# Layer 0's output projection: from filler in the last head pair to the norm and gate stage

**Profile.** One profiled execution on the slowest core, in us unless ns is written; L12 is line 12 of the kernel. 1 busy time (PEld: TensorE's weight loads), 2 busy tenths in 40 slices (PEclk: granted clock), 3 DMA queues, 4 the chain that ended last, 5 costly groups with the idle time before them and its releaser, 6 DMA issues.

```text
span 3683.8 us, 58225 instructions; the slowest of 8 cores (3642.6 to 3683.8 us)
## 1 busy us (share of the span) xinstructions
PE 3248.9 (88%) x22764; PEld 1326.7 (36%) x22764; DVE 2350.0 (64%) x4106; ACT 1953.0 (53%) x2295; POOL 35.8 (1%) x71
## 2 busy tenths in 40 slices
PE   1889989999989999978738999799999899999896
PEld 1333334444443333322323333444444433332223
DVE  2667577544657777757636665865446677777465
ACT  1688753000249899972126887520002599899611
POOL 0000000000000000000000000000000000000000
PEclk9999989999999999998869999899999999999777
DMA  6011014220000110033370000152200011101233
GB/s 147 10 28 28 25 33 83 51 46 1 1 14 22 34 29 22 19 57 68 81 182 19 26 27 22 30 92 42 46 1 1 17 27 32 26 25 26 45 66 120
DMA packets 78471, 153.79 MB, mean 42 GB/s; under 512 B 45138, under 2 KB 45266, under 8 KB 73844
## 3 DMA queue, kind: packets, MB, share of 16 engines
q0 software_dynamic: 8880, 78.79, 12.1%
q1 hardware_dynamic: 69316, 71.28, 6.4%
HBM read 209.94 MB, written 17.30 MB: 62 GB/s over the span
## 4 chain that ended last, share of the span: by engine, by line
PE 61%; DVE 16%; DMA 9%; ACT 8%; issue 4%; SPq 2%; DVEq 0%; ACTq 0%
PE ps L928 21%; PE ps L656 11%; PE ps L747 9%; PE ps L796 9%; ACT pool L1221 5%; DMA z<-pool 3%; DVE pool L1493 3%; DMA pool<-row_sums 3%; SPq L170 2%; PE ps L774 2%; PE ps L654 2%; DMA row_sums<-z 2%; PE ps L1016 2%; PE ps L645 2%; DVE pool L1510 1%
## 5 line engine op out<-in xcount | busy, mean ns | idle before, releaser
L1221 ACT ACTIVATE pool<-ps,negc 128x1024 bf16<-128x1024 f32 (+3 forms) x1664 | 1659.1, 1071 | 300.2 <-DVE pool L1493 130.4
L928 PE MATMUL ps<-pool 128*128 128x512 bf16 x4096 | 908.2, 382 | 12.1 <-DVE xres L1668 12.1
L656 PE MATMUL ps<-pool 128*64 128x512 bf16 (+1 forms) x5992 | 760.9, 343 | 10.1 <-DVE pool L1443 5.1
L747 PE MATMUL ps<-pool 64*128 64x512 bf16 (+3 forms) x3328 | 637.5, 380 | 105.7 <-ACT pool L1221 91.6
L1493 DVE TENSOR_TENSOR pool<-pool 128x1024 bf16<-128x1024 bf16 x960 | 654.6, 684 | 67.5 <-ACT pool L1221 39.1
L796 PE MATMUL ps<-pool 128*64 128x512 bf16 (+3 forms) x3328 | 661.9, 394 | 2.0 <-DVE pool L1501 1.5
L1668 DVE SCALAR_TENSOR_TENSOR xres<-ps,w,xres 128x512 f32<-128x512 f32 x512 | 378.8, 749 | 386.5 <-PE ps L928 386.4
L928 PEld LDWEIGHTS ps<-pool 128*128 128x128 bf16 x4096 | 397.2, 98 | 502.9 <-issue 26.2
L1159 ACT ACTIVATE lnv<-mv,cst 128x2 f32<-128x2 f32 x64 | 19.2, 300 | 929.0 <-DVE mv L1358 929.0
L747 PEld LDWEIGHTS ps<-pool 64*128 64x128 bf16 x3328 | 159.5, 93 | 687.1 <-ACT pool L1221 480.0
L656 PEld LDWEIGHTS ps<-pool 128*64 128x64 bf16 x5992 | 332.4, 111 | 200.4 <-issue 27.8
(11 more groups left out here) (178 smaller groups left out, 2081.1 us busy)
## 6 DMA issues: line engine op xcount, KB each, us to landing
pool<-row_sums SPq DMA_DIRECT2D x256, 128.0 KB, 2.9
pool<-w_exp POOLq DMA_DIRECT2D x16, 2048.0 KB, 16.1
xres<-x SPq DMA_DIRECT2D x16, 1024.0 KB, 43.6
out<-xres SPq DMA_DIRECT2D x16, 1024.0 KB, 5.9
pool<-w_l1qk POOLq DMA_DIRECT2D x16, 512.0 KB, 5.6
pool<-w_l0o POOLq DMA_DIRECT2D x2, 2048.0 KB, 40.0
z<-pool SPq DMA_DIRECT2D x256, 2.0 KB, 1.7
pool<-w_l1v POOLq DMA_DIRECT2D x8, 512.0 KB, 7.3
```

The costliest lines, as they stand in the source:

```text
L656: ins = pe.go(pe.e.matmul(out[64 * h:64 * h + 64], lhsT[:, 64 * h:64 * h + 64], rhs, start=start, stop=stop, tile_position=(0, 64 * h)))
L747: ins = pe.go(pe.e.matmul(self.bank(2 * sl + h, 512 - c0, c0), self.pl(self.kbuf(hp) + kt * 128, 128, 64 * h, 64 * h + 64), self.pl(qc + h ...
L928: ins = pe.go(pe.e.matmul(self.bank(b), self.pl(P1 + c * 2048 + t * 128, 128), self.pl(self.EXPERT_AT[ex] + c * 1024 + nh * 512, 512), sta ...
L1221: ac.go(ac.e.activation(at[:, :, c0:512], src, AF.Exp, bias=self.negc[:, hp % 2:hp % 2 + 1], scale=1.0)).then_inc(self.t_ex[L].sem)
```

**Starting point.**

| What | Value |
|---|---|
| time, median of 3 runs | 3669.77 us (3663.61 to 3801.67) |
| profiled execution, its own time | 3685.38 us |
| profiled execution, span | 3683.8 us |
| TensorE matmuls busy | 3248.9 us (88%) |
| VectorE busy | 2350.0 us (64%) |
| ScalarE busy | 1953.0 us (53%) |
| gate matmuls (L898, L903), first sequence, 505 to 625 us | 5.7 + 5.5 us |

**Task.**

```python
# layer 0
x = x + attn0(layernorm(x))          # low-rank q, k, v; causal softmax; out @ W_o
x = x + experts0(layernorm(x))       # softmax gate, threshold 0.1, 8 experts
# layer 1
x = x + attn1(layernorm(x))          # full attention; ctx @ W_out + b_out
x = x + groups1(layernorm(x))

# the part that the change touches
out = jnp.einsum('bhqk,bkhd->bqhd', attn, V).reshape(Bx, Sx, N_HEADS * D_K)
return out @ W_o                     # 1024 x 1024
```

**Patch.** The number of pieces that run as filler becomes a pair, one number for each layer: none in layer 0, six in layer 1 as before. In layer 0 the norm and gate stage makes all eight pieces of a group in one accumulation; the filler groups and their additions to `x` are gone, and the stage's projection waits for the weights itself.

```diff
-WOUT_SPLIT = 6
+WOUT_SPLIT = (0, 6)
...
-        wout = [(("w", t, oh), j, WOUT_SPLIT, 1.0) for t in range(NT)
-                for oh in range(2) for j in range(WOUT_SPLIT)]
+        split = WOUT_SPLIT[0 if causal else 1]
+        wout = [(("w", t, oh), j, split, 1.0) for t in range(NT)
+                for oh in range(2) for j in range(split)]
...
+                pe.wait_ge(self.d_w0o, s, 0)
                 pe.wait_ge(self.t_cn[0], s, 28 + t // 4)
-                for c in range(WOUT_SPLIT, 8):
+                for c in range(WOUT_SPLIT[0], 8):
                     ins = pe.go(pe.e.matmul(
                         self.bank(2 + oh), self.pl(P0 + c * 2048 + t * 128, 128),
                         self.pl(P2 + c * 1024 + oh * 512, 512),
-                        start=c == WOUT_SPLIT, stop=c == 7))
+                        start=c == WOUT_SPLIT[0], stop=c == 7))
...
         def wo2(t):
             for oh in range(2):
-                dv.wait_ge(self.t_fe[0], s, p0.groups[("w", t, oh)])
                 dv.wait_ge(self.c_wo, s, 2 * t + oh)
```

More of the change, by code:

```diff
@@ L725, in pe_fill @@
                 pe.wait_ge(self.d_w0o if L == 0 else self.d_w1o, s, 0)
-                pe.wait_ge(self.t_cn[L], s, (WOUT_SPLIT - 1) * 4 + t // 4)
+                pe.wait_ge(self.t_cn[L], s, (WOUT_SPLIT[L] - 1) * 4 + t // 4)
             ins = self.pe_halves(pe, self.bank(b),
@@ L1001, in pe_groups @@
                     pe.wait_ge(self.t_cn[1], s, 28 + k // 4)
-                    for c in range(WOUT_SPLIT, 8):
+                    for c in range(WOUT_SPLIT[1], 8):
                         pe.go(pe.e.matmul(
@@ L1005, in pe_groups @@
                             self.pl(P0 + c * 1024 + oh * 512, 512),
-                            start=c == WOUT_SPLIT, stop=False))
+                            start=c == WOUT_SPLIT[1], stop=False))
                     pe.go(pe.e.matmul(self.bank(2 + oh), self.ones[0:2, :],
```

**Forecast.** TensorE was taken to bound the last head pair, VectorE the norm stage. Per sequence 35 us saved less 25 given back, 2 x (35 - 25) = 20 us saved, gave 3,650 us, between 3,605 and 3,695.

**Effect.** Faster: a run takes 0.84% less time than it did.

The changed kernel takes 3636.59 us (median of 4 runs, 3630.17 to 3642.67). Against the kernel before, its ratio is 0.9916, with a 95% interval from 0.9903 to 0.9929: of about 3,667 us that is 31 us less, between 26 and 36. (The kernel before also had two much slower runs, 3801.67 and 4039.05 us; such runs, which show a lower clock on one die wherever the clock is on record, are left out of every time and ratio here.)

What follows compares the result with a forecast made beforehand.

Steps and rivals of the forecast that it cites:

- the two limits that the forecast named: TensorE sets the pace in layer 0's last head pair (9.97 of 10 us busy), VectorE in the norm and gate stage (9.76).
- the price of the moved work in the norm stage: Norm and gate stage: 192 full-width matmuls added at about 0.24 us each, giving back 25 us a sequence.
- The other term: Last head pair of layer 0: taking out 192 pairs of half matmuls saves 35 us a sequence.
- The limit in the last head pair: Layer 0's last head pair: TensorE sets the pace before; without the filler, ScalarE and the rest of TensorE hold it.
- 75 us should become about 42: Layer 0's last head pair: without the projection's filler, its stretch shrinks from 75 us to about 42.
- The filler units that ran behind the end of the head pair: After the last head pair's end: the few filler units there go too, counted within the 35 us taken off.
- 1 us more for each: Norm stage, first eight tiles: TensorE needs 5.8 us a tile against VectorE's 4.7, perhaps 1 us more each.
- 2 to 2.5 us more for each: Norm stage, last eight tiles: with the first expert TensorE needs 9 us against 6.0, 2 to 2.5 us more each.
- The way to the other side: Emptier head pair lets TensorE fall to half clock; projection begins at twice its price, head pair gains little: about 3,715 us.

**Why the prediction was near in the total and wrong in both terms.**

The change gains 31 us because in the last head pair TensorE's filler made ScalarE wait, and in the norm stage TensorE had room: in a sequence the head pair became 25.7 us shorter (66.8 to 41.1) and the norm stage only 11.4 longer (132.7 to 144.1). With the filler left out and nothing put in its place, the kernel took 54 us less; with the full projection added to the norm stage and the filler kept, 26 us more. Forecast were 20 us less, 3,650 us in a range from 3,605 to 3,695; measured were 3636.59 us. The direction held, and so did the two limits that the forecast named, but the gain was half as large again. The step that failed is the price of the moved work in the norm stage: 25 us a sequence were forecast, 11.4 measured, since a tile's work took TensorE 4.75 us and not 5.8, and since one round that already took 9.1 us hid what was added to it. The other term was too large as well, 35 us against 25.7. That two errors of 13.6 and 9.3 us mostly cancelled is luck, and it brought the total as near as it is.

- The limit in the last head pair, TensorE, and after the change ScalarE: right. TensorE was busy for 66.75 of 66.80 us; afterwards ScalarE works 35.46 of 41.10 and waits 2.1 us for scores, not 27.5.
- "75 us should become about 42": the 42 was right (41.1), the 75 wrong. The stretch was taken from 430 to 505 us, and had some of the head pair before and of the work behind it within; between VectorE's copies of the last contexts of the two head pairs it is 66.8 us. So the term of 35 us measured 25.7. The filler units that ran behind the end of the head pair, counted as a gain of their own, gave none: with the filler left out and nothing put in its place, the time from the end of attention to the second expert stayed at 133.5 us against 132.7. VectorE's first addition to `x` came 3.7 us after the end of attention, where it had come after 4.4.
- "1 us more for each" of the first eight tiles, 8 in all: wrong. Up to VectorE's addition of tile 8 the stage grew by 2.4 us. The price of a matmul, 0.24 us, and of a tile's transposes, 1.3 us, were averages over a stage that ran in part at half clock (1.2 GHz), and gave TensorE 5.8 us a tile. In the kernel after, the clock from 508.6 to 527.6 us was 1.00 and a tile took 4.75 us, which is VectorE's own round of 4.7: 3.47 for 16 matmuls of the projection, 0.89 for the transposes. The 0.7 us for a tile's gate products was a sum of busy times, of which the chain of work holds 0.39, and here the clock is not the reason: their busy time in the stage is the same after the change (5.6 + 5.5 us, before 5.7 + 5.5).
- "2 to 2.5 us more for each" of the last eight tiles, 16 to 20 in all: right for a round (8.2 against 6.0), too large for the sum. In the round in which VectorE computes the gate it took 9.1 us already, so the added matmuls were hidden there. From tile 8 to tile 15 the stage grew by 7.9 us, behind tile 15 by 1.1. With the 2.4 us of the first eight tiles, the term of 25 us measured 11.4.
- The way to the other side, TensorE falling to half clock in the emptier head pair and beginning the projection at twice its price: it happened only in part. The granted clock was 0.92 in the head pair, 0.66 at the lowest (456 to 461 us), and the head pair still fell to 41.1 us. The first tiles' projection then ran at 1.00. Only tile 5's fell into a stretch at 0.59, mostly the lower level of 1.2 GHz, after TensorE had been busy for 4.11 of 7.5 us, and took 6.05 us, where later tiles took 3.47. Over the whole norm stage the clock rose from 0.86 to 0.96.

Of the 41.7 us of matmuls that moved into the norm stage of a sequence, then, 11.4 made the stage longer, and 15.7 went into time in which TensorE had stood idle (23.3 us of the stage before, 7.6 after). The remaining 14.6 do not show as busy time, as TensorE's busy time rose by 27.1 only. Of these, 3.8 us are the filler's last 17 matmuls, which before ran behind the end of attention and are gone from this stage (kernel before, core 5, 499.4 to 632.1 us):

```profile
L654 PE MATMUL ps<-pool 128*128 128x512 bf16 x17 | 3.8, 380 | 0.0
```

For the other 10.8 the higher clock is the likely reason, as the same 256 transposes went from 20.3 to 17.1 us; but no run held the clock fixed to show it.

**What to carry to other kernels.**

Work that fills one engine's gaps is free only until that engine is the limit: look for the stretch in which another engine waits for the filled one (here ScalarE, 27.5 us), and for a stretch in which the filled engine has room, and move only as much as brings both level. Here, by the windows of one core, half of the moved pieces brought 18.1 us in a sequence at no cost, the other half 7.6 at a cost of 11.9; the times with half of them moved and with all, 3632.12 and 3636.59 us, are too close to tell apart. Take the price of an instruction from a stretch at the clock that it will run at, and the ends of a stage from events, not from a rounded window.

**What the runs showed of the hardware that was not expected.**

Two matmuls with 64 columns of weights each were no dearer as a pair than one full matmul in the same place: with full-width filler the head pair took 71.0 us, with pairs of halves 66.8, and the whole kernel took 15 us more with full-width filler. The Trainium skill, "TensorEngine Tiling (Array Packing)", section "Key Properties", has that tiles run in parallel and that a change of the tiling mode drains TensorE. The first agrees with these numbers. The second would fit them, as the contexts and sums between the units use the 64-column form too; that the switches are the cause was not tried by itself.
